# One transformer block with top-2 experts: gates applied by ScalarE and expert rows summed by accumulating scatters

## Chip, cores and metric

One core of a Trainium2 chip runs the whole program in one launch. The metric is the device time of the program in microseconds; a time stands for the median of several executions. The engines are TensorE (PE, matmuls; PEld is its weight load), VectorE (DVE), ScalarE (ACT), GpSimd (POOL) and SyncE (SP, which only issues DMAs here). GpSimd issues the indirect DMAs, whose row numbers lie in a tile.

## What is computed

All data are float32. The input makes 4096 tokens (16 sequences of 256) of 256 features. Three stages follow.

```
h = tokens(x)                                   # 16 x 256 x 256, from a state-space kernel
h = h + attention(layernorm(h))                 # 16 heads of 16, per sequence
y = layernorm(h)
probs = softmax(y @ router_w + router_b)        # 16 experts
vals, idx = top_k(probs, 2);  vals /= sum(vals) + 1e-9
pos = running count of the token's expert; within = pos < 640      # capacity
row = expert_mlp[idx](y) * vals * within        # silu(y@wg) * (y@wu) @ wd, width 352
h = h + y + mlp_shared(y) + row[first] + row[second]
```

The reference gives an expert 640 places; a pair (token, expert) beyond them adds nothing. The last line's `y` and the sums go to the output.

## The kernel before

The program has three stages, each with its own block of engine programs; at the end of a block all engines meet. Inside a block each engine runs its instructions in the order in which the code gives them, and waits on semaphores.

**Stage one** (`make_tokens`) makes the tokens and writes them to DRAM. SyncE also clears `pair_rows_scratch`, a DRAM tensor with a row for each of the 8192 pairs, with four DMAs from the tile `zero`.

**Stage two** (`attend`) is a software pipeline over the sequences, `for c in LOOPS` with eight steps `i` in each. The tail of the pipeline for sequence `u = c - 2`: VectorE adds the projection to `h_tok` (L974) and takes statistics (L878, L883); GpSimd adds epsilon (L686), takes the power -0.5 (L687), subtracts the mean (L701) and multiplies (L704) to get `y`; SyncE stores `y` to `y_scratch`; TensorE transposes it (L1050), ScalarE copies it to `y_t` (L824), and TensorE multiplies by the router's weights. In the last iteration ScalarE and VectorE also split the shared MLP's weights (L864, L1034). A split makes a high part by a rounded copy on ScalarE and a low part, whole minus high, on VectorE; a product then takes three matmuls (high times high, low times high, high times low). The class `Router` turns the logits into the two experts of a token, the place in the expert's list, and the gate, for four sequences at a time, three groups inside stage two (`ROUTE`) and the last (`TAIL`) in stage three. The expert lists come from products of selection rows (L1453, L1455, made by GpSimd and VectorE) on TensorE (L1468). `indices` turns the summed table into two lists of row numbers, `pair_of` (the pair's row) and `row_of` (the token's row).

**Stage three** (`experts`) runs 25 units: four blocks of the shared MLP (4, 4, 4 and 2 tiles of 128 tokens), 16 experts with five tiles of 128 places each, and five more shared blocks (4, 4, 4, 4 and 2 tiles). TensorE runs gate and up products of unit i (L1670), then the down product of unit i - 1 (L1701). ScalarE: `x_high` (L1735 from `y_t`, L1732 for experts), silu (L1789), high half of the hidden rows (L1744). VectorE: `x_low` (L1815), product (L1889), low half (L1823), and for shared blocks the addition to `h_tok` (L1923). The expert's output goes from PSUM to `yb` (ScalarE, L1768) and from there by an indirect DMA, five per expert, into `pair_rows_scratch` (L1939). The expert's input comes by five indirect gathers from `y_scratch` into `xg` (L1932). GpSimd's order is: gathers of experts 0 to 2, then for each n the gathers of expert n + 3 and the scatters of expert n:

```python
for n in range(E):
    if n + 3 < E:
        fetch(n + 3)
    send(n)
```

After the last scatter SyncE reads the pair rows back, 32 DMAs of 256 KB, one for each tile. Each tile is combined: gate times row, added to `h_tok`, for both pairs. VectorE does the upper 16 tiles (L1842, two per tile), placed among its work for the last four shared blocks; GpSimd does the lower 16 (L1958, L1961, L1962). SyncE stores finished tiles to the output.

## Time and profile before

| | us |
|---|---|
| median of 3 executions | 923.39 (922.7 to 933.41) |
| profiled execution, its own time | 929.31 |
| span of its instructions | 927.6 |

The mean granted clock of TensorE was 0.914 of full speed. Busy shares of the span: matmuls 87%, weight loads 75%, VectorE 69%, GpSimd 56%, ScalarE 49%. Times inside the program are microseconds from the span's start. Stage one ends near 116, stage two near 519.5; the experts' units lie between 579 and 863, and the tail behind them. An engine's busy share says little by itself: each stage has its own limit, and what counts is the wait that ends last there.

### The profile page before, as it was taken

How to read it: one execution, taken by the hardware profiler on the slowest of the kernel's cores; microseconds unless marked ns; L12 is line 12 of the kernel's file. 1: busy time of each engine (PE TensorE's matmuls, PEld its weight loads, DVE VectorE, ACT ScalarE, POOL GpSimd, SP SyncE). 2: the span in 40 equal slices, each digit the busy share in tenths (PEclk: the TensorE clock that was granted, in tenths of full speed). 3: DMA queues.
4: the chain of work that ended last, by engine and by line, in shares of the span. 5: the costliest groups of instructions: out<-in, count | busy, mean ns of one | idle time of the engine just before them, and what ended most of it. 6: DMA issues, size and time to landing. Idle time of an engine off the chain costs nothing. (4 is left out here: it accounts for less than half of the span.)

```text
span 927.6 us, 19439 instructions
## 1 busy us (share of the span) xinstructions
PE 803.4 (87%) x7195; PEld 695.9 (75%) x7195; DVE 642.5 (69%) x1310; ACT 451.2 (49%) x941; POOL 518.1 (56%) x700
## 2 busy tenths in 40 slices
PE   3245448999999999999897699999999999999977
PEld 3245447767777677777665578999999999999767
DVE  6999545688888988888744586664654645643697
ACT  4111121476766666666553223555655655554321
POOL 1999132335454446664575844346656656633795
PEclk9566675699999999999988799999999999999999
DMA  9532369675666566555220301343354444411565
GB/s 318 199 69 48 70 140 180 80 98 83 99 105 100 82 100 88 83 83 82 49 72 12 105 1 58 104 147 126 127 168 133 129 161 132 150 65 52 171 200 197
DMA packets 94820, 103.53 MB, mean 112 GB/s; under 512 B 26280, under 2 KB 81160, under 8 KB 94728
## 3 DMA queue, kind: packets, MB, share of 16 engines
q1 hardware_dynamic: 86616, 80.92, 39.4%
q0 software_dynamic: 7680, 20.98, 7.0%
q8 instruction: 58, 0.95, 0.5%
q10 hardware_dynamic: 432, 0.39, 0.2%
q14 instruction: 34, 0.28, 0.1%
HBM read 45.02 MB, written 31.46 MB: 82 GB/s over the span
## 5 line engine op out<-in xcount | busy, mean ns | idle before, releaser
L1670 PE MATMUL bank<-xt,split 128*128 128x320 f32 (+5 forms) x1476 | 251.1, 327 | 14.4 <-DVE hf L1889 8.1
L1670 PEld LDWEIGHTS bank<-xt,split 128*128 128x128 f32 (+1 forms) x1476 | 224.9, 182 | 29.7 <-DVE hf L1889 9.8
L916 DVE TENSOR_REDUCE mx<-bank 128x2 f32<-128x512 f32 x256 | 164.6, 685 | 43.6 <-PE bank L1078 43.2
L1889 DVE TENSOR_TENSOR hf<-bank,sg 128x320 f32<-128x320 f32 (+5 forms) x123 | 63.6, 517 | 142.9 <-ACT sg L1789 140.8
L849 ACT ACTIVATE pr<-bank 128x512 f32<-128x512 f32 x256 | 139.7, 598 | 42.2 <-PE bank L1082 41.1
L1939 POOL DMA_INDIRECT pair_rows_scratch<-yb,pair_of x80 | 78.4, 980 | 93.7 <-ACT yb L1768 74.5
L1701 PE MATMUL bank<-split,hid 128*128 128x256 f32 (+1 forms) x1008 | 126.1, 284 | 0.7 <-DVE h_tok L1923 0.7
L1701 PEld LDWEIGHTS bank<-split,hid 128*128 128x128 f32 (+1 forms) x1008 | 122.9, 191 | 1.5 <-issue 0.9
L1932 POOL DMA_INDIRECT xg<-y_scratch,row_of x80 | 92.1, 1151 | 54.4 <-issue 23.5
L1789 ACT ACTIVATE sg<-bank 128x320 f32<-128x320 f32 (+5 forms) x123 | 56.7, 461 | 129.2 <-PE bank L1670 126.3
L1078 PE MATMUL bank<-split 48*128 48x256 f32 x512 | 105.0, 322 | 14.9 <-DVE mx L916 9.7
L1078 PEld LDWEIGHTS bank<-split 48*128 48x128 f32 x512 | 74.2, 196 | 42.7 <-issue 17.5
L1082 PE MATMUL bank<-split 50*128 50x256 f32 x512 | 103.4, 318 | 1.6 <-ACT pr L849 1.6
L352 PE MATMUL bank<-w_pow,g_all 64*64 64x64 f32 x1024 | 39.4, 344 | 50.3 <-DVEq L278 50.3
L352 PEld LDWEIGHTS bank<-w_pow,g_all 64*64 64x64 f32 x1024 | 38.4, 247 | 51.4 <-issue 51.4
L1082 PEld LDWEIGHTS bank<-split 50*128 50x128 f32 x512 | 72.7, 193 | 4.6 <-ACT pr L849 3.4
L1744 ACT ACTIVATE hid<-hf 128x320 fp32r<-128x320 f32 (+5 forms) x123 | 60.1, 488 | 28.0 <-DVE hf L1889 28.0
L686 POOL TENSOR_TENSOR vare<-mv,eps 128x2 f32<-128x2 f32 x32 | 6.3, 197 | 118.5 <-DVE mv L883 118.5
L1098 PE MATMUL bank<-pr,va 128*32 128x256 f32 x1024 | 71.6, 399 | 0.1
L1823 DVE TENSOR_TENSOR hid<-hf,hid 128x320 fp32r<-128x320 f32 (+5 forms) x123 | 65.4, 532 | 3.0 <-ACT hid L1744 0.3
L1043 PE MATMUL bank<-xt,wqk 128*128 128x256 f32 x360 | 55.5, 309 | 2.8 <-DVE xt L900 2.1
L1043 PEld LDWEIGHTS bank<-xt,wqk 128*128 128x128 f32 x360 | 49.7, 210 | 7.3 <-issue 2.8
(215 smaller groups left out, 1351.0 us busy)
## 6 DMA issues: line engine op xcount, KB each, us to landing
split<-raw SPq DMA_DIRECT2D x189, 128.0 KB, 4.8
pair_rows_scratch<-zero SPq DMA_DIRECT2D x4, 2048.0 KB, 15.4
raw<-pair_rows_scratch SPq DMA_DIRECT2D x32, 256.0 KB, 3.0
raw<-in_L_ffn_w_gate_dram SPq DMA_DIRECT2D x16, 352.0 KB, 3.7
raw<-in_L_ffn_w_up_dram SPq DMA_DIRECT2D x16, 352.0 KB, 4.3
h_scratch<-h_out SPq DMA_DIRECT2D x32, 128.0 KB, 2.8
y_scratch<-y SPq DMA_DIRECT2D x16, 256.0 KB, 2.7
raw<-in_L_ffn_w_down_dram SPq DMA_DIRECT2D x16, 256.0 KB, 4.8
```

The source lines that it names most:

```text
L352: last = nc.tensor.matmul(psum[2 * b + s][64 * j:64 * j + 64, q * LB:(q + 1) * LB], g_all[h, r, :, :, g * GP + 2 * q + j].rearrange("p c a ...
L849: A_(pr[:, 2 * (i % 4) + k].rearrange("p t s -> p (t s)"), psum[S2B + k], ACT.Exp, scale=SCALE).then_inc(p_ready, 1)
L916: nc.vector.tensor_reduce(mx[:, :, 2 * j + k], psum[S1B + k].rearrange("p (t s) -> p t s", t=QT), AX.X, ALU.max).then_inc(s1_max, 1)
L1043: last = mm(out, l, r, start=(k == 0), stop=(k == len(pairs) - 1))
L1078: last1 = mm(psum[S1B + k][:, q * S:(q + 1) * S], qs(n1)[r, h1 + k, q * P:(q + 1) * P], ks(n1)[r, h1 + k], start=True, stop=True)
L1082: last2 = mm(psum[S2B + k][:, q * S:(q + 1) * S], ks(c)[r, h2 + k, q * P:(q + 1) * P], qs(c)[r, h2 + k], start=True, stop=True)
L1098: last = mm(psum[POB][32 * j:32 * j + 32, (g % 2) * S:(g % 2 + 1) * S], va[:, n % NV, kt, 17 * h:17 * h + 32], pr[:, h % 8, kt], start=(kt ...
L1670: last = mm(psum[bank + q % 2][0:FW[f], 0:cw], gu[:, l, dt, g, f * P:f * P + FW[f]], x_view(i, r)[:, dt, c0:c0 + cw], start=(m == 0), stop ...
L1701: last = mm(psum[DB + q % 2][:, (s % 2) * D:(s % 2 + 1) * D], hid[0:FW[f], i % 2, l, f, s * P:(s + 1) * P], dn[0:FW[f], r, f], start=(m == ...
L1823: TT(hid[0:FW[f], i % 2, 1, f, c0:c0 + cw], hf[0:FW[f], q % 2, 0:cw], hid[0:FW[f], i % 2, 0, f, c0:c0 + cw].bitcast(F32), ALU.subtract).th ...
L1932: G.indirect_dma_start(xg[:, n % 2, s], None, y_dram, bass.IndirectOffsetOnAxis(ap=row_of[:, NS * n + s:NS * n + s + 1], axis=0)).then_inc ...
L1939: G.indirect_dma_start(y2_dram, bass.IndirectOffsetOnAxis(ap=pair_of[:, NS * n + s:NS * n + s + 1], axis=0), yb[:, s], None).then_inc(sent ...
```

## The change

- An expert's rows are scaled by their gates when ScalarE takes them out of PSUM. For that a row of `y_scratch` has four numbers more (gate and expert number for both pairs), stored by SyncE from the tile `gate` once per group of four sequences. They come along with the gathered row; VectorE picks the one that belongs to the expert (`gates_of`, three operations over 128x5 per expert).
- The scatter adds its rows to `sum_scratch`, a row per token, with the DMA's own addition. Empty places go to rows behind the tokens. GpSimd waits before each expert's scatters until those of the expert before have landed, and before a gather until the gates of the expert that used the buffer have been read.
- One list of row numbers (`sum_row`) serves gather and scatter.
- SyncE reads the sums back in eight DMAs of 512 KB, the second half into the weights' split tile; VectorE adds them to `h_tok` two tiles at a time (`add_z`). GpSimd does no arithmetic there.
- Stage one clears `sum_scratch` and the rows of `y_scratch` behind the tokens instead of the pair rows.
- End of stage two: the shared weights are split one iteration and more earlier, piece by piece. The last sequence's `y` is made by VectorE (`last_y`, two operations over 256 columns) after GpSimd's root. ScalarE and VectorE split the first four tiles' `y_t` there (`first_x`), so stage three's first unit needs no split of its own.

```diff
@@ make_tokens, SyncE
-            for k in range(4):
-                sp.dma_start(pairs_v[k].rearrange("p (a d) -> p a d", d=512),
-                             zero[:].unsqueeze(1).to_broadcast([P, 8, 512])).then_inc(cleared, 16)
+            sp.dma_start(rows_v, zero[:, 0:rows_v.shape[2]].unsqueeze(1).to_broadcast(rows_v.shape)).then_inc(cleared, 16)
+            sp.dma_start(rest_v, zero[:].unsqueeze(1).to_broadcast(rest_v.shape)).then_inc(cleared, 16)
@@ attend, ScalarE
+                    for k in {(C - 1, 7): (0,), (C, 1): (1, 2)}.get((c, i), ()):
+                        act.wait_ge(sw_loaded, 64)
+                        whole, high, low = shared_w.pieces(0, *shared_w.shared())[k]
+                        A_(high, whole, ACT.Copy).then_inc(sw_high, 1)
                     if (c, i) == (C + 1, 3):
-                        act.wait_ge(sw_loaded, 64)
-                        for whole, high, low in shared_w.pieces(0, *shared_w.shared()):
-                            A_(high, whole, ACT.Copy).then_inc(sw_high, 1)
+                        high, low = shared_w.first_x()
+                        A_(high, y_t[:, :, 0:high.shape[2]], ACT.Copy).then_inc(first_hi, 1)
@@ attend, VectorE
+            def last_y():
+                dve.wait_ge(ln2_rstd, 1)
+                dve.wait_ge(yt_ps, C - 1)
+                dve.wait_ge(router.y_stored, 16 * (C - 1))
+                for t in range(QT):
+                    last = TS(y[:, t], h_tok[:, QT * (C - 1) + t], mv[:, 1, t, 0:1], rstd[:, 1, t:t + 1],
+                              ALU.subtract, ALU.mult)
+                    if t < QT - 1:
+                        ch.tick(last)
+                last.then_inc(y_ready, 1)
...
+                    if (c, i) == (C, 0):
+                        shared_low(0)
+                    if (c, i) == (C + 1, 1):
+                        shared_low(1)
+                        shared_low(2)
                     if (c, i) == (C + 1, 4):
-                        dve.wait_ge(sw_high, 3)
-                        for whole, high, low_ in shared_w.pieces(0, *shared_w.shared()):
-                            TT(low_, whole, high.bitcast(F32), ALU.subtract)
+                        last_y()
+                        high, low_ = shared_w.first_x()
+                        dve.wait_ge(first_hi, 1)
+                        TT(low_, y_t[:, :, 0:low_.shape[2]], high.bitcast(F32), ALU.subtract)
@@ experts, ScalarE
-                    A_(yb[:, 2 * j:2 * j + w].rearrange("p s d -> p (s d)"), psum[DB + q % 2][:, 0:w * D],
-                       ACT.Copy).then_inc(yb_ready, 1)
+                    for s in range(2 * j, min(2 * j + 2, NS)):
+                        last = A_(yb[:, s], psum[DB + q % 2][:, (s % 2) * D:(s % 2 + 1) * D], ACT.Copy,
+                                  scale=router.best[:, n % 2, s:s + 1])
+                    last.then_inc(yb_ready, 1)
@@ experts, VectorE
+            def gates_of(n):
+                dve.wait_ge(g_in[n % 2], 16 * NS * (n // 2 + 1))
...
+                STT(out=a, in0=at[:, :, 1], scalar=float(n - E), in1=at[:, :, 0], op0=ALU.is_equal,
+                    op1=ALU.mult).then_inc(gate_chain, 1)
+                STT(out=b, in0=at[:, :, 3], scalar=float(n - E), in1=at[:, :, 2], op0=ALU.is_equal,
+                    op1=ALU.mult).then_inc(gate_chain, 1)
+                dve.wait_ge(gate_chain, 2 * n + 2)
+                TT(both, a, b, ALU.add).then_inc(gated, 1)
+            def add_z(k):
+                if 2 * k % Z == 0:
+                    dve.wait_ge(z_in[2 * k // Z], 16)
+                ht = h_tok[:, 2 * k:2 * k + 2]
+                TT(ht, ht, z_tiles(2 * k, 2), ALU.add).then_inc(z_added, 1)
@@ experts, GpSimd
             def send(n):
+                if n:
+                    pool.wait_ge(sent[(n - 1) % 2], 16 * NS * ((n - 1) // 2 + 1))
                 for s in range(NS):
                     pool.wait_ge(yb_ready, R[unit_of(n)] * n + s // 2 + 1)
-                    G.indirect_dma_start(y2_dram,
-                                         bass.IndirectOffsetOnAxis(ap=pair_of[:, NS * n + s:NS * n + s + 1], axis=0),
-                                         yb[:, s], None).then_inc(sent[n % 2], 16)
+                    G.indirect_dma_start(sum_dram,
+                                         bass.IndirectOffsetOnAxis(ap=sum_row[:, NS * n + s:NS * n + s + 1], axis=0),
+                                         yb[:, s], None, compute_op=ALU.add).then_inc(sent[n % 2], 16)
@@ experts, SyncE
+            for k in range(T // Z):
+                sp.dma_start(z_tiles(Z * k, Z), sum_v[:, Z * k:Z * k + Z]).then_inc(z_in[k], 16)
```

How the instructions stand, at two places. VectorE at the end of stage two, before (`split<-raw` is the shared weights' low half):

```order
L974 TENSOR_TENSOR h_tok<-bank,h_tok 128x512
...
L878 BN_STATS bn<-h_tok 128x6 x2
L883 BN_AGGR mv<-bn 128x2 x2
L1474 TENSOR_TENSOR xg<-bank,xg 128x80
L1034 TENSOR_TENSOR split<-raw,split 128x1408
L1034 TENSOR_TENSOR split<-raw,split 128x512
L1034 TENSOR_TENSOR split<-raw,split 96x256
L502 UNCONDITIONAL_BRANCH
L1805 UNCONDITIONAL_BRANCH
L1815 TENSOR_TENSOR xt<-y_t,xt 128x1024
L1368 TENSOR_TENSOR xg<-xg,rb 128x128
```

The same place in the changed kernel:

```order
L955 TENSOR_TENSOR split<-raw,split 128x512
L955 TENSOR_TENSOR split<-raw,split 96x256
L1000 TENSOR_TENSOR h_tok<-bank,h_tok 128x512
...
L888 BN_STATS bn<-h_tok 128x6 x2
L893 BN_AGGR mv<-bn 128x2 x2
L1519 TENSOR_TENSOR xg<-bank,xg 128x80
L946 TENSOR_SCALAR y<-h_tok,mv,rstd 128x256 x2
L1066 TENSOR_TENSOR split<-y_t,split 128x1024
L502 UNCONDITIONAL_BRANCH
L1857 UNCONDITIONAL_BRANCH
L1404 TENSOR_TENSOR xg<-xg,rb 128x128
```

The weights' low halves moved ahead of the statistics (the widest an iteration earlier still), the making of `y` came in, and the first tokens' low half crossed the boundary of the stages (the two branches).

VectorE in the tail, one shared block and the start of the next, before:

```order
L1815 TENSOR_TENSOR xt<-y_t,xt 128x1024
L1842 SCALAR_TENSOR_TENSOR h_tok<-raw,gate,h_tok 128x256 x2
L1889 TENSOR_TENSOR hf<-bank,sg 96x512
L1823 TENSOR_TENSOR hid<-hf,hid 128x512
L1842 SCALAR_TENSOR_TENSOR h_tok<-raw,gate,h_tok 128x256 x4
L1823 TENSOR_TENSOR hid<-hf,hid 96x512
L1923 TENSOR_TENSOR h_tok<-bank,h_tok 128x512 x2
```

and in the changed kernel:

```order
L1867 TENSOR_TENSOR xt<-y_t,xt 128x1024
L1905 TENSOR_TENSOR h_tok<-h_tok,raw 128x512
L1949 TENSOR_TENSOR hf<-bank,sg 96x512
L1875 TENSOR_TENSOR hid<-hf,hid 128x512
L1905 TENSOR_TENSOR h_tok<-h_tok,raw 128x512 x2
L1875 TENSOR_TENSOR hid<-hf,hid 96x512
L1986 TENSOR_TENSOR h_tok<-bank,h_tok 128x512 x2
```

Two narrow operations with a gate gave way to one wide addition, in the same places.

## Rows read from the trace of the kernel before

**Rows 1.** Expert period, tail: us, busy PE, PEld, DVE, ACT, POOL, clock, DMA share, GB/s.

```profile
731.15:748.14 16.99, 16.99 (x130) 16.98 (x129) 9.25 (x18) 9.80 (x21) 10.91 (x11) 1.00 0.45 142
...
863.52:927.60 64.08, 52.57 (x306) 45.08 (x306) 54.40 (x71) 16.54 (x29) 48.65 (x48) 0.95 0.60 197
```

**Rows 2.** Chain that ended last, in order of time: start, us, what.

```profile
560.31 2.79 PE bank L1670 x12
...
571.46 4.27 PE bank L1701 x36
...
851.92 5.33 PE bank L1701 x45
...
924.26 0.69 DVE h_tok L1923
```

**Rows 3.** Timeline, end of attention and start of stage three: start, us, engine, line.

```profile
500.03 0.72 POOL L687 TENSOR_TENSOR rstd<-vare,half 128x2 f32<-128x2 f32 x1
...
507.52 0.69 DVE L974 TENSOR_TENSOR h_tok<-bank,h_tok 128x512 f32<-128x512 f32 x1 [0.28 <-PE bank L1043]
...
510.65 0.20 POOL L686 TENSOR_TENSOR vare<-mv,eps 128x2 f32<-128x2 f32 x1 [1.38 <-DVE mv L883]
510.71 2.55 DVE L1034 TENSOR_TENSOR split<-raw,split 128x1408 fp32r<-128x1408 f32 x3
510.93 1.97 POOL L687 TENSOR_TENSOR rstd<-vare,half 128x2 f32<-128x2 f32 x1
...
514.24 1.04 POOL L704 TENSOR_TENSOR y<-y,rstd 128x512 f32<-128x512 f32 x1
...
519.54 1.06 ACT L1735 ACTIVATE xt<-y_t 128x1024 fp32r<-128x1024 f32 x1 [0.29 <-PEq L502]
...
520.63 1.23 DVE L1815 TENSOR_TENSOR xt<-y_t,xt 128x1024 fp32r<-128x1024 f32 x1 [7.37 <-ACT xt L1735]
...
522.00 7.48 PE L1670 MATMUL bank<-xt,split 128*128 128x512 f32 x24 [2.98 <-DVE xt L1815]
...
542.12 0.71 POOL L1455 TENSOR_SCALAR yb<-xg,column,ids 128x80 f32<-128x80 f32 x1
...
545.89 1.01 PE L1468 MATMUL bank<-yb 128*128 128x80 f32 x8
```

**Rows 4.** Groups of instructions, 440 to 928 us: busy us, mean ns.

```profile
L1842 DVE SCALAR_TENSOR_TENSOR h_tok<-raw,gate,h_tok 128x256 f32<-128x256 f32 x32 | 26.6, 831 | 0.8
...
L1834 DVE TENSOR_TENSOR split<-raw,split 128x512 fp32r<-128x512 f32 x16 | 10.9, 680 | 0.0
...
L1768 ACT ACTIVATE yb<-bank 128x256 f32<-128x256 f32 x16 | 6.2, 385 | 7.5 <-PE bank L1701 7.5
```

**Rows 5.** GpSimd's issues in one expert's period, and all scatters (min/median/max ns).

```profile
721.35 1.68 POOL L1932 DMA_INDIRECT xg<-y_scratch,row_of  x1 [0.30 <-issue]
...
728.87 1.00 POOL L1939 DMA_INDIRECT pair_rows_scratch<-yb,pair_of  x1 [3.34 <-ACT yb L1768]
...
735.30 0.99 POOL L1932 DMA_INDIRECT xg<-y_scratch,row_of  x1 [0.30 <-issue]
...
L1939 POOL DMA_INDIRECT pair_rows_scratch<-yb,pair_of x80: 969/974/1002, 610.0 to 860.5; - x80
```

**Rows 6.** Timeline where the experts end.

```profile
854.49 0.60 ACT L1768 ACTIVATE yb<-bank 128x512 f32<-128x512 f32 x1 [1.94 <-DMA pair_rows_scratch<-yb,pair_of]
...
862.96 22.58 SPq L1991 DMA_DIRECT2D raw<-pair_rows_scratch  x17
```

**Rows 7.** DMA issues: KB each, median us from issue to landing.

```profile
out_dram<-h_tok SPq DMA_DIRECT2D x7, 512.0 KB, 4.0
xg<-y_scratch,row_of POOLq DMA_INDIRECT x80, 3.5
pair_rows_scratch<-yb,pair_of POOLq DMA_INDIRECT x80, 2.4
```

**Rows 8.** Instructions that write the attention's normalized rows (min/median/max ns).

```profile
L935 DVE TENSOR_SCALAR xn<-h_tok,mv,rstd x6: 399/410/1355, 121.1 to 135.8; 128x256 f32<-128x256 f32 x6
```

More of the change, by code:

```diff
@@ L1347, in constants @@
         done(G.tensor_copy(self.em, em))
-        done(G.tensor_copy(self.first[:], first))
+        done(G.tensor_copy(self.nobody, nobody))
         done(G.tensor_copy(self.iota_p, ip))
@@ L1538, in pieces, with experts @@
                 (rdn[0:r, f], dn[0:r, 0, f], dn[0:r, 1, f])]
-def experts(nc, weights, router, ident, psum, h_tok, y_t, y_dram, y2_dram, out):
+def experts(nc, weights, router, ident, psum, h_tok, y_t, y_dram, sum_dram, out):
     E, D, F, CAP = weights.E, weights.D, weights.F, router.CAP
@@ L2035, in vision_tower_block @@
                    weights)
-        experts(nc, weights, router, ident, psum, h_tok, y_t, y_dram, y2_dram, out)
+        experts(nc, weights, router, ident, psum, h_tok, y_t, y_dram, sum_dram, out)
 _INS = ['x', 'L0_tok_log_dt', 'L0_tok_inv_A_real', 'L0_tok_A_imag', 'L0_tok_B_ri', 'L0_attn_W_qkv', 'L0_attn_b_qkv',
```

188 lines of the change are left out of this document (96 added, 92 removed).

## Prediction

> **What bounds the kernel now.** I read the stretches first, then the chain of waits, then the timeline at the two places where the chain leaves TensorE. In the experts' stage TensorE has no idle time: one expert's period is 16.99 us, all of it matmuls, with VectorE at 9.25 us and GpSimd's DMA issues at 10.91 [rows 1]. Nothing that VectorE, ScalarE or GpSimd do there shows in the time as long as each stays under 17 us. From 863.52 us it is otherwise: in 64.08 us TensorE has 52.57 us of matmuls and VectorE 54.40 us of work, and the chain runs through VectorE, mostly its combining line L1842, down to the last addition at 924.26 [rows 1, 2]. The third place is the end of attention, 507 to 522 us, where a serial chain goes from VectorE's sum over GpSimd's normalization to TensorE, and after the boundary between the stages once more through ScalarE and VectorE (the split of the first tokens) before TensorE starts at 522.00 [rows 3]. So the change is worth what it takes from the tail and from this hand-over, less what it puts into the 17 us period.
>
> **The tail.** Removed: 32 operations of L1842 (26.6 us on VectorE), and all GpSimd arithmetic beside them [rows 4]. Added: 16 additions over 512 columns with both inputs in SBUF; the same kind took 0.68 us (L1834) [rows 4], so 10.9 us. VectorE's load falls from 54.4 to about 54.4 - 26.6 + 10.9 = 38.7 us, and TensorE becomes the bound. Its work from 863.52 on, counted from rows at full clock [rows 2]: three blocks of four tiles with three gate/up groups of 2.79 us each, 25.1; the gate/up of the last block, of two tiles, half of 8.4, 4.2; four down products of 4.27, 17.1; the last one half of that, 2.1. That is 48.5 us, to 912.0. Behind it come the last addition (0.69) and what now stands between the last addition's end, 924.95, and the span's end, 927.6: 2.65 us for the last store. End: 915.4 instead of 927.6, a gain of **12.2 us** if nothing new is late. Per four-tile block VectorE then has about 9.9 us (three products 2.1, three low halves 2.1, the token split 1.23, two additions of 0.69, 4.5 new additions 3.1) against TensorE's 12.6, so it follows.
>
> What is late next is the accumulating scatter. Its landing appears in no trace so far. From below it is that of the plain scatter, 2.4 us; from above I put the plain gather's 3.5 us on top, a read of the row before the write: 5.9 [rows 7]. I take 2 us more than now, a little over the middle. The Trainium skill, "DMA: Bandwidth & Descriptors", Rules for kernel authors, says that an accumulate reads its destination first and writes it later with nothing holding the bytes in between, so that an earlier one has to be waited for; no row here shows an accumulate. The issue on GpSimd takes 0.97 to 1.00 us now; from below the same, from above a gather's and a scatter's issue together, 0.99 + 1.00 = 1.99 [rows 5]. I take +0.2 us, near the plain form, since the indices and the rows are the same.
> This bites once on the path, at experts 14 and 15, whose down products lie only 8 us apart. ScalarE's first copy of expert 15 already waited for the scatter of 14 and began at 854.49 [rows 6]. It moves by 2 + 5 x 0.2 = 3.0 us to 857.5, and takes 0.75 instead of 0.60 us (two scaled copies, 0.385 each [rows 4], overlapping a little). TensorE wants that bank for the third group of the down product at about 856.2 (it begins at 851.92 and a group takes 2.13, half of 4.27); now the bank is free at 855.1, then at 858.25: a stall of 2.1 us. With the bounds: 0 to 7.5 us. The eight loads of sums (512 KB each) then begin about 6 us later than 862.96, at 869; one of this size lands in 4.0 us [rows 7], at 873. VectorE wants the first at about 872.5, and TensorE is then inside a down product of 4.27 us, which hides a microsecond or two. The others are wanted every 4.2 us and arrive sooner at the tail's present rate of 197 GB/s [rows 1]: 2.7 us each. I add 0.6 us for VectorE and TensorE getting out of step. Tail: 12.2 - 2.1 - 0.6 = **9.5 us gained**.
>
> **The hand-over.** Two low halves of the shared weights (L1034's pieces of 512 and 256 columns, 0.68 us by a like operation [rows 4] and some 0.4 for the half as wide) now stand before the sum L974 at 507.52; VectorE had 0.28 us idle there [rows 3], so the sum is 0.9 later. One copy of indices more adds 0.2. GpSimd's variance starts at 511.75 instead of 510.65. Its root takes 0.72 us as at 500.03, not 1.97: the long one lay beside VectorE's L1034, which has moved away [rows 3]. The Trainium skill, "SBUF — State Buffer", Who interferes with whom, says that a VectorE instruction with two SBUF inputs contends with a GpSimd instruction that reads SBUF; this pair agrees, and by it the last token split, which now runs beside GpSimd's residual addition, would stretch that addition to some 2.5 us, still short of the router product's end. Then VectorE itself normalizes: two operations of about 0.41 us [rows 8], done at 513.7, where GpSimd's two passes ended at 515.3 [rows 3]. Gain 1.6 us. Transposes, copy and router product follow as before, so the boundary falls at 517.9 instead of 519.5. Behind it ScalarE's and VectorE's split of the first four tiles, from 519.54 to 521.87, is no longer waited for; it was done ahead, in ScalarE's and VectorE's gaps. TensorE starts at 518.0 instead of 522.00: **4.0 us gained**. Until about 543 VectorE's router chain sets the pace; it starts at once as well and moves by 3.8 to 4.0. GpSimd's selection rows start only 1.6 us earlier, but lose stalls beside the split; they ended at 542.83, and TensorE took the last of them at 545.89 [rows 3], 3.1 us later, enough for the difference of 2.4.
>
> **What costs nothing.** Each expert gets three tiny VectorE operations and two waits (about 0.7 us beside 9.25), in an idle gap of 1.3 us before the next product. ScalarE's five scaled copies take 5 x 0.385 = 1.9 us in all in place of three wider ones, a few tenths more beside 9.80 [rows 1, 4]. Without that cover each microsecond would count 16 times. GpSimd's gather now waits for the gates, set at about 734.6 in the period shown; it began at 735.30 [rows 5], so the cover is 0.7 us, with 3 us of idle behind it. Queued behind this wait is the scatter, needed only 11 us later. The gates' stores (three in attention, one ahead of the third expert's weights) and the sums' clearing lie on SyncE's queue beside work with microseconds to spare; the clearing shrinks from 8.4 MB to 5.5 MB and nobody waits for it. The gathers carry 1,040 bytes instead of 1,024.
>
> **The sum.** 929.31 us, the profiled execution's own time, less 9.5 and 4.0, is 915.8. That execution lies 5.9 us above the median of the runs shown; by the median, 923.39 - 13.5 = **909.9 us**.
>
> **The rivals.**
> *The scatter's issue becomes the bound (slower).* GpSimd's period is 10.91 us busy plus ten gaps of 0.30, 13.9 of 16.99 [rows 1, 5]. Each scatter issue may grow by 0.62 us before the period passes 17. What exceeds is saved up first: expert k's last scatter is issued by 735.0 and lands at 736.4; its first was issued at 728.87, right behind ScalarE's copy, and the next copy into that buffer comes one period after it, at about 745.0 [rows 5]: 8.5 us of slack. With an issue of s us the loss is 13 x (13.9 + 5(s - 0.97) - 17.0) - 8.5; it eats the whole gain at s = 1.9, a little under the upper bound. At 2.3 us, between this and the longest gather beside VectorE plus a scatter, 1.68 + 0.97, it is 38 us: **948 us**. For it: the gather stretches to 1.68 us [rows 5]. Against: in 80 issues the scatter never left 0.97 to 1.00 [rows 5]. Chance 0.06; another 0.07 for s between 1.9 and 2.2, 921 to 941 us.
> *The tail gives only half, or the hand-over nothing.* If the scatter lands and is issued at the upper bounds, the stall is 7.5 us, and the sums come as much later, so VectorE holds TensorE in one more place: the tail gives 1 to 4, with 4.0 from the hand-over 5 to 8, and the time is **915 to 918**. If GpSimd's selection rows or another wait takes the place of the split, the hand-over gives 1 and the time is 913. Chance 0.17 for ending above 915.
> *More than I count.* No stall at all and both gains in full: 16.2 us, 907.2. TensorE also ran its first 24 matmuls after 522 in 7.48 us, where the same two groups take 5.58 later on [rows 2, 3], after an idle of 2.98; with that idle gone the clock may rise sooner, up to 1.9 us, and the tail's last down product may gain in the same way. Then **903 to 905**. Chance 0.13 for below 905.
> *The change does not do what it says* cannot be for the arithmetic; what may fail is that VectorE remains the bound in the tail, since its order is in line: that is the second rival.
>
> **Chances and range.** Forecast, 905 to 915: 0.57. Above 915 up to 921: 0.17. 921 to 941: 0.07. Above: 0.06. Below 905: 0.13. A measurement of this kernel tells some 2% from no change, 18.5 us, so faster means below 904.9 and slower above 941.9: 0.13, 0.81 and 0.06. The range 903 to 921 leaves out the two slow cases and a little below.
>
> **What the new profile would show.** Right: a last addition within a few microseconds of TensorE's last matmul, TensorE without gaps over 1 us from 865 on, 0.68 us for each new addition, TensorE's first expert-stage matmul near 518, the period of 17.0 us unchanged, and 2 to 3 us of idle on TensorE or ScalarE before the third group of expert 15. Wrong: a scatter issue over 1.6 us, an expert period over 17.1, VectorE waiting for loads of sums more than once, or the normalization ending after 514.5.

## The result and the profile after

| | before | changed |
|---|---|---|
| median, same chip (4 executions each) | 928.4 (922.7 to 934.6) | 915.13 (913.63 to 917.72) |
| ratio of the times | | 0.9855, 95% 0.9811 to 0.9899 |
| profiled execution, its own time / span | 929.31 / 927.6 | 913.92 / 912.2 |
| mean granted clock of TensorE | 0.914 | 0.920 |

The changed kernel is 13.3 us faster by the medians, 15.4 between the profiled executions; a gain of 13.5 was forecast, and a time of 909.9. The ratio is clear of 1, but within the 2% that the forecast counted as no change. In each further comparison below the kernel before ran again on the same chip, with a median between 927.9 and 929.3. The changed kernel itself ran again only beside the last experiments (916.47); elsewhere a difference to its 915.13 is one between chips, and the stretches below are the better evidence.

To see where the time went I cut every trace at four starts that each kernel has: T, TensorE's last transposes of an attention output (503.59 us before); E, its first matmul of expert 0; S1, that of the shared block behind the last expert; S2, that of the block after it, where the tail begins. The tail ends with the span. The numbers are differences of start times in the timeline, in us.

| | 0 to T | T to E | E to S1 | S1 to S2 | tail |
|---|---|---|---|---|---|
| before | 503.59 | 75.63 | 269.74 | 14.56 | 64.08 |
| changed | 500.68 | 71.43 | 268.59 | 19.81 | 51.69 |
| before, again | 503.40 | 75.72 | 269.73 | 14.56 | 64.19 |
| changed, again | 502.51 | 72.58 | 268.42 | 19.76 | 51.63 |

T to E gives 4.2 us and the tail 12.4, and the piece between the last expert and the tail takes 5.25 back; 2.9 us lie ahead of T and 1.15 among the experts. The windows of the changed kernel at these places (times from the span's start, length, then busy time and count of PE, PEld, DVE, ACT, POOL, granted clock, DMA share, GB/s) answer to [rows 1]:

```profile
500.20:514.64 14.44, 10.18 (x49) 9.20 (x49) 9.21 (x29) 3.02 (x6) 9.75 (x12) 0.61 0.15 39
572.11:840.78 268.67, 268.42 (x1996) 267.83 (x1997) 153.46 (x336) 161.91 (x359) 187.52 (x141) 1.00 0.59 127
840.78:860.51 19.73, 15.56 (x83) 12.99 (x81) 3.25 (x5) 5.85 (x12) 13.46 (x10) 0.91 0.50 58
860.51:912.20 51.69, 48.34 (x306) 42.49 (x306) 33.88 (x55) 16.07 (x29) 1.33 (x1) 1.00 0.53 166
```

Read the last row beside the tail's row of before. TensorE does the same 306 matmuls in 48.34 us without a gap between them; the other 3.35 us are the last addition and the last store. VectorE is busy 33.88 us, not 54.40. GpSimd has only the end of its last scatter (1.33 us). In the experts' stretch TensorE has no gap, as before.

The chain of waits of the changed kernel, from the last expert to the end (start, us, what), answers to [rows 2]:

```profile
839.28 1.55 POOL sum_scratch L2005
840.83 0.30 issue
841.13 1.55 POOL sum_scratch L2005
...
844.84 1.55 POOL sum_scratch L2005
846.40 0.31 issue
846.70 3.70 DMA sum_scratch<-yb,sum_row
...
850.50 0.85 ACT yb L1820 x2
851.35 0.04 issue
851.39 2.28 PE bank L1751 x9
853.67 6.13 PE bank L1720 x24
859.81 0.70 issue
860.51 8.55 PE bank L1720 x36
869.06 4.26 PE bank L1751 x36
...
902.65 6.21 PE bank L1751 x54
908.86 0.02 issue
908.88 0.69 DVE h_tok L1986
```

It goes through GpSimd's scatters of expert 14 and the landing of the last one to ScalarE's first copy of expert 15, and only then to TensorE. From 860.51 to 908.86 it is TensorE without a break. In the kernel before the same stretch of the chain was VectorE's for the most part, L1842.

The scatter itself, all 80 of them, shows both of its new prices (ns, min/median/max; landing in us); [rows 5] and [rows 7] had 0.97 us and 2.4 us:

```profile
L2005 POOL DMA_INDIRECT sum_scratch<-yb,sum_row x80: 1549/1557/2318, 601.6 to 859.5; - x80
DMA to landing us min/median/max: 3.5/3.8/4.9
```

What follows on TensorE, in its timeline (start, us, count, in brackets the idle time before and what ended it):

```profile
843.50 4.43 PE L1751 MATMUL bank<-split,hid 128*128 128x256 f32 x36
851.39 2.28 PE L1751 MATMUL bank<-split,hid 128*128 128x256 f32 x9 [3.47 <-ACT yb L1820]
853.47 6.33 PE L1720 MATMUL bank<-xt,split 128*128 128x512 f32 x24
```

The 5.25 us are three things: 3.47 us idle; nine matmuls in 2.28 us that take 1.07 at full clock (5.33 for 45 in [rows 2]), so 1.2 us at half the clock (granted 0.51 from 851.39 to 853.47); and 24 matmuls in 6.33 us against 5.75 before, 0.6 us (granted 0.89).

The hand-over in the changed kernel's timeline, which answers to [rows 3]:

```profile
508.62 0.72 POOL L691 TENSOR_TENSOR rstd<-vare,half 128x2 f32<-128x2 f32 x1
509.46 0.24 DVE L1519 TENSOR_TENSOR xg<-bank,xg 128x80 f32<-128x80 f32 x1 [1.20 <-PE bank L1513]
509.62 0.73 DVE L946 TENSOR_SCALAR y<-h_tok,mv,rstd 128x256 f32<-128x256 f32 x2
510.41 1.12 PE L1082 MATMUL bank<-ident,y 128*128 128x128 f32 x4 [0.98 <-DVE y L946]
510.43 2.17 POOL L753 TENSOR_TENSOR h_tok<-h_tok,y 128x512 f32<-128x512 f32 x1 [1.09 <-DVE y L946]
514.64 8.42 PE L1720 MATMUL bank<-split 128*128 128x512 f32 x24 [0.54 <-PEq L502]
```

VectorE's two operations stand where GpSimd's two passes were, and TensorE starts the shared blocks 0.54 us after it is allowed to, not 2.98. But its first 24 matmuls take 8.42 us, not 7.48.

### The profile page after: what moved, and what is told of

It is laid out like the page before. It is cut to its first block and busy times, and to the rows that moved or that the text cites. A ratio compares the mean times of both kernels' runs of the same rounds, so it can differ in the third digit from the quotient of the medians.

```text
span 912.2 us, 19462 instructions
## 1 busy us (share of the span) xinstructions
PE 800.3 (88%) x7195; PEld 692.9 (76%) x7195; DVE 627.2 (69%) x1345; ACT 459.2 (50%) x973; POOL 509.1 (56%) x650
## 5 line engine op out<-in xcount | busy, mean ns | idle before, releaser
L1720 PE MATMUL bank<-xt,split 128*128 128x320 f32 (+4 forms) x1440 | 237.4, 322 | 2.8 <-DVE xt L1863 1.4
L1720 PEld LDWEIGHTS bank<-xt,split 128*128 128x128 f32 (+1 forms) x1440 | 215.8, 179 | 14.8 <-issue 3.7
L2005 POOL DMA_INDIRECT sum_scratch<-yb,sum_row x80 | 127.3, 1591 | 55.8 <-ACT yb L1820 36.6
L1996 POOL DMA_INDIRECT xg<-y_scratch,sum_row x80 | 86.3, 1079 | 55.5 <-issue 19.8
L1110 PE MATMUL bank<-split 48*128 48x256 f32 x512 | 103.1, 316 | 15.3 <-DVE mx L926 9.7
L1110 PEld LDWEIGHTS bank<-split 48*128 48x128 f32 x512 | 72.2, 191 | 43.1 <-DVE mx L926 17.4
L1820 ACT ACTIVATE yb<-bank,best 128x256 f32<-128x256 f32 x80 | 34.4, 473 | 40.1 <-PE bank L1751 33.9
```

The lines of the kernel that those rows point to most:

```text
L1110: last1 = mm(psum[S1B + k][:, q * S:(q + 1) * S], qs(n1)[r, h1 + k, q * P:(q + 1) * P], ks(n1)[r, h1 + k], start=True, stop=True)
L1720: last = mm(psum[bank + q % 2][0:FW[f], 0:cw], gu[:, l, dt, g, f * P:f * P + FW[f]], x_view(i, r)[:, dt, c0:c0 + cw], start=(m == 0), stop ...
L1996: G.indirect_dma_start(xg[:, n % 2, s], None, y_dram, bass.IndirectOffsetOnAxis(ap=sum_row[:, NS * n + s:NS * n + s + 1], axis=0)).then_in ...
L2005: G.indirect_dma_start(sum_dram, bass.IndirectOffsetOnAxis(ap=sum_row[:, NS * n + s:NS * n + s + 1], axis=0), yb[:, s], None, compute_op=A ...
```

## The experiments

### Which operations made the tail long

The prediction took VectorE's 32 combining operations (26.6 us) for the cause. Two kernels cut one engine's combining to a single column each and leave the other's whole. The number of instructions stays in both.

```diff
# without GpSimd's combining (kernel before)
+                ht, rows = ht[:, 0:1], rows[:, :, 0:1]
-                link(G.tensor_tensor(rows, rows, gate[:, :, t:t + 1].to_broadcast([P, 2, D]), ALU.mult))
+                link(G.tensor_tensor(rows, rows, gate[:, :, t:t + 1].to_broadcast([P, 2, 1]), ALU.mult))
# without VectorE's combining (kernel before)
-                    STT(out=ht, in0=yg[:, k, m], scalar=gate[:, m, t:t + 1], in1=ht, op0=ALU.mult,
+                    STT(out=ht[:, 0:1], in0=yg[:, k, m, 0:1], scalar=gate[:, m, t:t + 1], in1=ht[:, 0:1], op0=ALU.mult,
```

> The kernel before with GpSimd's combining of the lower 16 tiles cut to one column; the other 255 columns of those tiles lack the experts' part. It asks why the tail took 64 us. My theory of the prediction: VectorE's own 32 combining operations (26.6 us) bind it, so without GpSimd's arithmetic the tail stays over 60 us. Rival: it is the two engines beside each other that stretch VectorE's work (27.8 us of its other work in the tail before, 23.0 us for the same work in the changed kernel); then VectorE's busy time falls by about 5 us or more and the tail with it, to 56 to 59 us.

> The kernel before with VectorE's combining of the upper 16 tiles cut to one column; the other 255 columns of those tiles lack the experts' part. GpSimd combines its 16 tiles in full. My theory: with 32 small operations of some 0.1 us in place of 0.83 each, VectorE is at about 31 us, TensorE binds, and the tail is 52 to 54 us, unless GpSimd itself ends last: it was busy 48.65 of the 64.08 us, from the arrival of the first pair rows on, so the end cannot come before about 55 us. I expect 55 us. Rival: VectorE's waits for GpSimd's tiles or for the loads of pair rows (32 loads of 256 KB) bind; then the tail stays at 58 us or more although both engines have less to do.

| | time | ratio to before | tail |
|---|---|---|---|
| without GpSimd's combining | 915.42 | 0.985 (0.9784 to 0.9916) | 52.72 |
| without VectorE's combining | 925.21 | 0.9937 (0.9897 to 0.9977) | 61.38 |

The theory of the prediction fell. With VectorE's instructions all in place the tail is 52.72 us, within 1.1 of the changed kernel's and shorter than the 56 to 59 of the rival. With VectorE's combining cut to one column and GpSimd's kept it is still 61.38: the 32 instructions that remain take 0.70 us each and not the 0.1 expected, so they still fill 22.4 us of VectorE's time. No run here takes these instructions away altogether and leaves GpSimd's. The tails as windows, of the kernel without GpSimd's combining and of the one without VectorE's:

```profile
866.58:919.30 52.72, 48.70 (x306) 42.60 (x306) 39.27 (x71) 16.21 (x29) 15.63 (x48) 0.99 0.74 240
```

```profile
860.92:922.30 61.38, 51.84 (x306) 45.09 (x306) 50.11 (x71) 16.33 (x29) 45.11 (x48) 0.93 0.64 206
```

VectorE's 71 instructions take 39.27 us where they took 54.40. The groups of instructions in the tail (busy us, mean ns) say which ones shrank. First the kernel without GpSimd's combining, then the one without VectorE's:

```profile
L1842 DVE SCALAR_TENSOR_TENSOR h_tok<-raw,gate,h_tok 128x256 f32<-128x256 f32 x32 | 15.4, 482 | 0.8
L1889 DVE TENSOR_TENSOR hf<-bank,sg 128x512 f32<-128x512 f32 x6 | 4.2, 692 | 7.2 <-ACT sg L1789 7.2
L1823 DVE TENSOR_TENSOR hid<-hf,hid 96x512 fp32r<-96x512 f32 x4 | 2.8, 690 | 0.2
L1815 DVE TENSOR_TENSOR xt<-y_t,xt 128x1024 fp32r<-128x1024 f32 x2 | 2.4, 1224 | 0.3 <-ACT xt L1735 0.2
```

```profile
L1842 DVE SCALAR_TENSOR_TENSOR h_tok<-raw,gate,h_tok 128x1 f32<-128x1 f32 x32 | 22.4, 699 | 0.8
L1889 DVE TENSOR_TENSOR hf<-bank,sg 128x512 f32<-128x512 f32 x6 | 4.1, 687 | 3.8 <-ACT sg L1789 3.7
L1815 DVE TENSOR_TENSOR xt<-y_t,xt 128x1024 fp32r<-128x1024 f32 x2 | 3.8, 1908 | 0.0
L1823 DVE TENSOR_TENSOR hid<-hf,hid 96x512 fp32r<-96x512 f32 x4 | 3.6, 890 | 0.2
```

An operation over 256 columns takes 482 ns with GpSimd quiet, 831 beside its arithmetic [rows 4]; one over a single column takes 699 ns beside it. So 0.35 of the 831 ns, and most of the 699, are not the operation's own: it waits for something that GpSimd holds. The token split (L1815) goes from 1224 to 1908 ns and the low half (L1823) from 690 to 890. L1889, which has one input in PSUM, stays at 0.69 us in both. The Trainium skill, "SBUF — State Buffer", Who interferes with whom, says that a VectorE instruction with two SBUF inputs contends with a GpSimd instruction that reads SBUF, and that the later of the two blocks fully until the other has finished, while one with at most one SBUF input does not contend outside the two-port modes. By that rule, the trace agrees: the three groups that stretch have two SBUF inputs, the one that doesn't has one.

The counter-test puts arithmetic on GpSimd back into the changed kernel, behind its last scatter, on a tile that nobody uses any more:

```diff
+            link = Chain(pool, pool_chain).link
...
+            unused = xg[:, 0, 0:2, 0:D]
+            for k in range(30):
+                link(G.tensor_tensor(unused, unused, unused, ALU.add))
```

> The changed kernel with 30 additions of 128x512 by GpSimd on an unused tile behind its last scatter, some 40 us of work that nothing waits for. The work of all other engines is the same. It asks whether GpSimd's arithmetic, as such, stretches VectorE's work in the tail, as the last run without GpSimd's combining suggests (VectorE 39.3 instead of 54.4 us busy with the same instructions). My theory now: it does. VectorE's busy time in the tail rises from 33.9 us to 41 to 46, mostly in the operations that have both inputs in SBUF, while those with an input in PSUM keep their 0.68 us; TensorE, with 48.4 us of matmuls, remains the bound for the most part, and the tail goes from 51.7 to 52 to 55 us. Rival: in the kernel before it was the sharing of h_tok and of the loaded rows that made VectorE slow, not the arithmetic; then nothing changes here.

The time was 923.44 us (0.9943 of before, 0.9911 to 0.9975) and the tail 60.41 us. The direction is that of my new theory; the size is well over its 52 to 55. Its tail, four of its groups, and two groups of the changed kernel to compare:

```profile
862.89:923.30 60.41, 52.45 (x306) 45.19 (x306) 51.12 (x55) 16.41 (x29) 41.87 (x31) 0.93 0.45 143
```

```profile
L1906 DVE TENSOR_TENSOR h_tok<-h_tok,raw 128x512 f32<-128x512 f32 x8 | 11.3, 1440 | 0.0
L1906 DVE TENSOR_TENSOR h_tok<-h_tok,split 128x512 f32<-128x512 f32 x8 | 8.7, 1120 | 0.0
L1987 DVE TENSOR_TENSOR h_tok<-bank,h_tok 128x512 f32<-128x512 f32 x9 | 5.9, 680 | 4.6 <-PE bank L1752 4.6
L1950 DVE TENSOR_TENSOR hf<-bank,sg 128x512 f32<-128x512 f32 x6 | 4.1, 678 | 1.4 <-ACT sg L1842 1.4
```

```profile
L1905 DVE TENSOR_TENSOR h_tok<-h_tok,raw 128x512 f32<-128x512 f32 x8 | 5.2, 682 | 0.0
L1986 DVE TENSOR_TENSOR h_tok<-bank,h_tok 128x512 f32<-128x512 f32 x9 | 5.9, 682 | 3.1 <-PE bank L1751 3.1
```

Both kinds of addition write `h_tok` and cover 512 columns. The one with both inputs in SBUF goes from 682 ns to 1440 and 1120, the one that reads PSUM stays at 680. Work of 41.9 us that nothing waits for costs VectorE 17.2 us and the tail 8.7; by the medians of the two kernels side by side it is 7.0 (923.44 against 916.47). GpSimd's additions end at 907.04, 16 us before the span does, so they do not end last themselves; the chain of waits goes through VectorE, whose operations with two SBUF inputs (L1906 and the low half L1876) make up over a third of it. Sharing of data is excluded, since the tile is nobody's.

### What the accumulating scatter costs

One kernel keeps everything and scatters plainly; two others take away only what the last expert waits for.

```diff
# scatter without addition
-                                         yb[:, s], None, compute_op=ALU.add).then_inc(sent[n % 2], 16)
+                                         yb[:, s], None).then_inc(sent[n % 2], 16)
# last rows elsewhere: expert 15's rows lie in the buffer of expert 14's gathered rows
+        def rows_at(n, s):
+            return xg[:, 0, s, 0:D] if n == E - 1 else yb[:, s]
-                        if n:
+                        if 0 < n < E - 1:
                             act.wait_ge(sent[(n - 1) % 2], 16 * NS * ((n - 1) // 2 + 1))
# last rows elsewhere, later adds: also
-                            upto = min(T // 2 * (FT * (i - LAST - 2) + j) // (FT * (NU - LAST - 2) - 3), T // 2)
+                            upto = min(T // 2 * max(FT * (i - LAST - 2) + j - 1, 0) // (FT * (NU - LAST - 2) - 4), T // 2)
```

> The changed kernel with plain scatters in place of accumulating ones; of a token's two rows only the later is kept, so one of the two is left out of the sum. Everything else stays, the waits too. My theory: the addition is what made the issue longer (0.97 to 1.55 us) and the landing later (2.4 to 3.8 us). Then issues are 0.97 us and landings 2.4 us, the copy of the last expert comes 5 x 0.58 + 1.4 = 4.3 us earlier, TensorE's wait there goes from 3.5 to under 0.5 us, and the time is 3.5 to 5 us under the changed kernel's, about 911. The expert period stays at 17.0, as GpSimd was under it in both. Rival: the longer issue comes from the rows (1,040 bytes apart in the gather, two streams of waits) and not from the addition; then the issue stays near 1.5 us and the time within 1 us of 915.

> The changed kernel, but ScalarE puts the rows of the last expert (15) where the gathered rows of expert 14 were, so that it needs no longer wait until the scatters of expert 14 have landed; GpSimd still waits for them before it scatters those of 15. My theory: the 5.34 us which the stretch between the last expert and the tail gained (14.39 to 19.73) are TensorE waiting for that copy, plus a lower clock after it. Then TensorE has no gap over 1 us between the down products of 14 and 15, the stretch falls by about 4.5 us, the tail of 51.7 us stays, and the time is 4 to 5 us under that of the changed kernel: about 910.5 where that has 915. Rival: the waiting is only passed on, since the scatters of 15 land no earlier and the sums come back no earlier; VectorE then waits for the first sums and the time stays at 914 to 916, with the idle time in the tail.

> The changed kernel with the last expert's rows where expert 14's gathered rows were (as in the run before with that edit alone) and with the first additions of sums one step later in VectorE's order, two in each of the remaining eight steps. My theory: in that earlier run TensorE lost 0.46 us and VectorE waited 4.17 us for the first sums; with this the stretch behind the last expert is 14.5 us, the tail 51.7 us, no wait over 0.1 us for the sums, and the time 0.8 us under the run with the one edit, 5.3 under the changed kernel: about 909.5 to 910. Rival: the additions, now 2 in each step, put VectorE behind TensorE later in the tail, near its end, and the tail is 52 to 54 us.

| | time | ratio to before | S1 to S2 | tail |
|---|---|---|---|---|
| scatter without addition | 907.6 | 0.9768 (0.9726 to 0.9809) | 14.69 | 51.67 |
| last rows elsewhere | 910.66 | 0.9798 (0.9769 to 0.9827) | 14.51 | 52.47 |
| the same, later adds | 911.26 | 0.9824 (0.979 to 0.9857) | 14.56 | 51.71 |

The issue's length comes from the addition: the plain scatter is back at 0.97 us and lands in 2.4, all else being equal.

```profile
L2005 POOL DMA_INDIRECT sum_scratch<-yb,sum_row x80: 967/972/1147, 598.3 to 850.3; - x80
DMA to landing us min/median/max: 2.4/2.4/3.6
```

The time is 7.5 us under the changed kernel's, 2.5 more than I expected. S1 to S2 gives 5.1 of them, and the stretches from T on no more than 5.7 in all; in its profile the rest lies ahead of T (497.95 us), where it has the changed kernel's instructions.

A second place for 128x5x256 numbers does the same for that stretch without touching the scatter: 14.51 us, no idle time. It is the buffer whose gathered rows are no longer needed by then, so it takes no memory. The rival was partly right too: the scatters of expert 15 begin only when those of 14 have landed, the first sums come at 869.98, and VectorE stood 4.17 us in front of them:

```profile
870.08 0.69 DVE L1908 TENSOR_TENSOR h_tok<-h_tok,raw 128x512 f32<-128x512 f32 x1 [4.17 <-DMA raw<-sum_scratch]
```

TensorE lost 0.46 us by it, and the tail is 0.8 longer. With the additions one step later the tail is 51.71 and TensorE has no gap over 0.7 us from S1 to the end; VectorE still waited 1.8 us for the first sums, not under 0.1 as expected, without effect on TensorE. The medians of the two can't be told apart. The stretches say that the last one is the best form of the change, 5.2 us shorter from S1 on than the changed kernel; by the medians both are 4 to 4.5 us under its 915.13. GpSimd's own wait between the scatters of two experts was left in, since two experts can add to the same row; no run shows what it costs.

### How near the scatter's issue is to being the bound

```diff
                     pool.wait_ge(yb_ready, R[unit_of(n)] * n + s // 2 + 1)
+                    link(G.memset(router.ids[:], 0.0))
+                    link(G.memset(router.column[:], 0.0))
```

> The changed kernel with two small clears of unused tiles by GpSimd ahead of each of its 80 scatter issues. It asks how far the scatter's issue is from being the bound: in the changed kernel GpSimd waits 1.17 us in each expert's period of 17.01 us. The two clears should take some 0.6 us together with their waits on each other, 3.0 us per expert. My theory, the one by which the prediction priced its slow rival: what exceeds 1.17 us is first taken from the slack between a scatter's landing and the next copy into the same buffer, and then each expert is longer by it: 13 x (3.0 - 1.17) - 8.5 = 15 us over the changed kernel's time (by the length that the clears really have, e each: 13 x (5e - 1.17) - 8.5). Rival: GpSimd's gathers are issued three experts ahead and give way, and the period stays at 17.0; then the time rises by no more than the 3 us at the last two experts.

The time was 929.5 us, 14.4 over the changed kernel's 915.13 and all that the change had brought. Its timeline of GpSimd:

```profile
738.79 1.63 POOL L2008 DMA_INDIRECT sum_scratch<-yb,sum_row  x1 [0.28 <-POOL column L2007]
739.83 0.75 POOL L2006 MEMSET ids<- 128x64 f32 x1
740.64 0.15 POOL L2007 MEMSET column<- 128x64 f32 x1
741.07 1.59 POOL L2008 DMA_INDIRECT sum_scratch<-yb,sum_row  x1 [0.28 <-POOL column L2007]
```

From one scatter to the next it is 2.28 us, 1.86 in the changed kernel: each pair of clears costs 0.42 us, not 0.6, since the first clear begins before the issue's row has ended. Per expert that is 2.1 us, 0.93 over the 1.17 that GpSimd waits. The first scatters of two experts in a row lay 17.70 to 18.72 us apart (twelve distances, mean 18.26), 1.25 over the period of 17.01. TensorE waited for ScalarE's `yb` 11 times, 9.4 us in all, and the nine matmuls behind each wait took 1.33 us where their share is 1.07. E to S1 grew by 12.3 us and S1 to S2 by 2.8, some 15 us. The medians say 14.4, or 13.0 against the changed kernel's 916.47 beside it; the profiled execution took 937.25 us, and what it has above that lies ahead of T (508.40 us). So GpSimd's period becomes the bound once its waiting is used up, and the rival (the gathers give way) is out. The 15 us agree with my expectation only because errors cancel: by the formula with the clears' real 0.42 us it would be 13 x 0.93 - 8.5 = 3.6, and with the measured excess 13 x 1.25 - 8.5 = 7.8. The slack of 8.5 us was read off plain scatters, which land 7.5 us after the first issue. The accumulating ones land 4 x 1.86 + 1.55 + 3.8 = 12.8 us after it, which leaves at most 4.2 of a period; with the clears it is 4 x 2.28 + 1.6 + 3.8 = 14.5, which leaves 2.5. TensorE's first wait for `yb` came with the third expert (644.95 us, 0.24 us), so the slack was used up within two periods.

### The hand-over from attention

```diff
# hand-over as before: last_y(), first_x() and the early split of the shared weights undone in the changed kernel
# hand-over alone: the same three put into the kernel before
# x split as before: of the three only this undone
             if i == 0:
-                return weights.first_x()[part]
...
+            x_high(0, 0)
             router.exponentials(act, TAIL)
...
+            x_low(0, 0)
```

> The changed kernel with the end of attention as it was: GpSimd normalizes the last sequence, the shared weights are split in one go near the end, and the first four tiles are split after the boundary. My theory: the hand-over (503.1 to 522.0 before, 500.2 to 514.6 changed) is worth 4.5 us; the stretch is 18.9 us again and the time 4 to 4.5 us over the changed kernel's, about 919.5. Rival: part of the 4.46 us was the clock or the run; then only 1 to 3 us come back and TensorE starts the shared blocks 16 to 17 us after the start of that stretch.

> The kernel before with the rearranged end of attention alone; combining, scatters and gates are as before. My theory: it gives 4 to 4.5 us by itself, time ratio to the kernel before 0.995, the stretch to the first matmul of the shared blocks 14.5 instead of 18.9 us, the tail 64 us as before. Rival: it gives nothing by itself, because GpSimd's selection rows and VectorE's router chain hold TensorE until about 543 us in either form; then the stretch gains 4.5 us and the next one (57.2 us) loses as much, ratio 1.000.

> The changed kernel with one third of the rearranged end of attention undone: the first four tiles are split after the boundary again, while VectorE still normalizes the last sequence and the shared weights are still split early. From TensorE's last transposes of the attention output to its first matmul of the shared blocks it was 18.41 us before and 13.96 us changed. My theory: the split after the boundary is worth 2.4 us of the 4.45 and the normalization 2.0, so this stretch is 16.4 us and TensorE's idle time ahead of the first matmul is 3.0 us instead of 0.5. The time is 2 to 4 us over the changed kernel's, depending on whether the first expert then runs at the lower clock (8.8 instead of 7.3 us for its first 48 matmuls, as in both kernels that had the old end). Rival: the split hides behind another wait at the boundary, and the stretch stays at 14 to 14.5 us; then the normalization alone was the gain.

| | time | ratio to before | T to first shared matmul | T to E | E to S1 |
|---|---|---|---|---|---|
| before / changed | | | 18.41 / 13.96 | 75.63 / 71.43 | 269.74 / 268.59 |
| hand-over as before | 920.23 | 0.9894 (0.9861 to 0.9926) | 19.31 | 75.93 | 269.92 |
| hand-over alone | 922.84 | 0.993 (0.9901 to 0.9959) | 14.25 | 72.30 | 268.27 |
| x split as before | 919.42 | 0.9913 (0.9882 to 0.9945) | 17.16 | 73.48 | 268.59 |

The hand-over gives its gain in either kernel. The old end has T to E between 75.6 and 75.9 us in all five profiles that have it, the new one between 70.9 and 72.6 in eight: the means are 75.70 and 71.96, a gain of 3.7 us. So the rival of the hand-over alone, that the router's chain and the selection rows would hold TensorE until 543 us anyway, is out. Of the 3.7, the split of the first four tiles is 0.9 to 1.5 and the normalization with the earlier weights the rest. There is one profile without that split, 73.48 us, against a mean of 71.96. In it the transposes at T take 1.10 us instead of 0.66, so TensorE is at its lower clock there; three profiles of the new end have that too, and they lie at 72.55 to 72.58, which gives the 0.9. In front of the first shared matmul the same split is 2.4 us against these three (17.16 against 14.72), up to 3.7 against the others, and 2.98 us of TensorE's idle time are back, as expected. The stretch itself was expected at 16.4 and not at 17.16. The difference between 2.4 and 0.9 is in good part the clock:

```profile
513.43 7.33 PE L1711 MATMUL bank<-xt,split 128*128 128x512 f32 x24 [2.98 <-DVE xt L1859]
```

These 24 matmuls take 7.33 us behind the idle time and 8.04 to 8.44 without it: starting earlier, TensorE does more of them at the lower clock, and 1.1 of the 2.4 us is paid back (8.43 or 8.44 us in those three). For the first 48 matmuls of expert 0 it goes the other way: 8.8 us in four of the five profiles with the old end (before, before again, the hand-over as before, without GpSimd's combining), 7.3 in the fifth (without VectorE's combining) and in all with the new end. That is the 1.2 to 1.5 us of E to S1. Why it falls so is open.

### Whose the start of attention is

Ahead of T the change has only small things (what stage one clears, the stores of the gates, the first of the early splits) and none between 160 and 205 us on TensorE, yet the first two profiles differ by 2.9 us at T, and at the first transposes of an attention output already by 4.1 (203.93 and 199.79). Both kernels ran once more as they are.

> The changed kernel once more, unchanged. It asks whether the clock between 160 and 205 us, at the start of attention, where the change has no instruction, belongs to the kernel or to the execution: it was 0.81 in the profile before and 0.89 in that of the changed kernel, and with it TensorE's first transposes of an attention output began at 203.9 and 199.8 us. Theory: it belongs to the execution; here it may be either. Rival: it belongs to the kernel; then 0.89 and 199.8 us again. The time 915 us.

> The kernel before once more, unchanged, for the same question: by the theory that the clock at the start of attention belongs to the execution it may be 0.81 or 0.89 here; by the rival it is 0.81 again and the first transposes begin at 203 to 204 us, and some 4 us of the gain come from there. Ratio to the kernel before 1.00.

The times were 916.47 (0.9849, 0.9787 to 0.9911) and 929.51 (1.0001, 0.9961 to 1.0041). The same window in the changed kernel, in its second profile and in the second of before:

```profile
160.00:205.00 45.00, 43.31 (x402) 31.30 (x401) 35.09 (x67) 28.78 (x58) 17.12 (x47) 0.89 0.72 95
```

```profile
160.00:205.00 45.00, 43.07 (x364) 31.54 (x362) 32.25 (x63) 25.70 (x52) 14.17 (x43) 0.80 0.69 91
```

```profile
160.00:205.00 45.00, 43.06 (x370) 31.33 (x369) 32.63 (x63) 26.27 (x54) 13.85 (x44) 0.81 0.69 91
```

The granted clock there is 0.89 in one execution of the changed kernel and 0.80 in the other, and the transposes begin at 204.53 us (199.79 in the first). So it belongs to the execution. Of the 4.7 us between these two, 1.8 are left at T. Between the two profiles with like clocks, before again and changed again, the difference is 12.7 us, and it is all in the stretches: 0.9 ahead of T, 3.1 from T to E, 1.3 from E to S1, -5.2 from S1 to S2, 12.6 in the tail.

## Why the prediction was right, and where it was wrong

**The total.** The gain came as forecast, 13.5 us against 13.3. The time did not: 909.9 was counted from a median of 923.39 for the kernel before, which gave 928.4 beside the changed one, and 915.13 lies in the part from 915 to 921, to which the forecast gave 0.17, just above the 905 to 915 with 0.57. That the gain agrees is partly luck. By the two profiles with like clocks it is 12.7 us. The piece with experts 14 and 15 took 5.2 where the stall and the 0.6 behind it were to take 2.7, and the hand-over gave 3.1 of 4.0; 0.4 more from the tail, 1.3 among the experts and 0.9 ahead of T, the last two without a term, made up for part of it.

**The tail.** The size held: 12.2 us gross was forecast and 12.4 came, with TensorE's work at 48.3 us (48.5 forecast), 0.68 us for each new addition and 2.6 us behind the last one. The reason did not hold. The step "VectorE's load falls by 26.6 us" took the durations of a trace for the cost of the operations. 32 combining operations cost 15.4 us when GpSimd is quiet, and VectorE's whole load of before 39.3 us, under TensorE's 48.7. What held TensorE was VectorE's waiting for GpSimd's arithmetic, which the prediction removed "beside" the 32 and priced at nothing. The forecast for VectorE, 38.7 us, was 4.8 too high for the same reason: the low halves and splits that stay shrank as well. The total came out because TensorE becomes the bound by either account. It would have misled anybody who had kept GpSimd's half and lightened VectorE's: the nearest runs are the 61.38 us with one column each, and the 60.41 us with VectorE's sixteen new additions beside arithmetic of GpSimd. The warning stood in [rows 4]: L1842 took 831 ns for 256 columns, and L1834 680 ns for 512.

**The stall at experts 14 and 15** is the step that was too small: 2.1 us with a range of 0 to 7.5, measured 5.25. The issue grew by 0.58 us where I took 0.2, five times; the landing by 1.4 where I took 2. Together 4.3 instead of 3.0, an idle time of 3.47. The rest, 1.8 us, is the lower clock that TensorE gets after such a gap, which the step didn't have at all. Behind it the step of 0.6 us for VectorE and TensorE out of step was not needed: no addition waited for its sums in the changed kernel.

**The hand-over.** 4.0 us by the first matmul of the shared blocks, 3.8 to 4.0 from there on. Measured: 4.45 and 3.7 (mean of eight against mean of five). The root took 0.72 us, the residual addition stretched to 2.17 where some 2.5 was forecast, and the normalization took the two operations of VectorE, after a wait for the list rows (509.46) that was not in the sum. The 2.4 for the split of the first tiles holds in front of the first shared matmul only; at E it is 0.9 to 1.5. That TensorE's clock might rise sooner with the idle time gone was listed as a possible gain of 1.9 us; it went the other way, 7.48 to 8.42.

**What was to cost nothing** cost nothing: the period is 17.01 us, and TensorE never waits in it. But the cover was thinner than written. Of 3.34 us of GpSimd's idle time per period [rows 5] 1.17 are left, and 0.42 us more per scatter cost 13 to 15 us. The rival by which the issue becomes the bound was given 0.06 with its decision at 1.9 us; the issue came at 1.55. That the whole gain is gone near 1.9 is about right (1.55 + 0.42 = 1.97), but by two errors that cancel. The period passes 17 at some 0.8 us of growth and not at 0.62, as the gathers take 5.2 us per expert instead of 6.0; and of the 8.5 us of slack no more than 4.2 could be there.

## What to carry to other kernels

A VectorE duration read beside busy GpSimd arithmetic is not a price: compare it with the same operation elsewhere, or with one that reads PSUM, before it is put into a sum. Work of GpSimd that reads SBUF can cost the kernel time even if nothing waits for it, so it is worth testing whether giving half of VectorE's SBUF additions to GpSimd loses more than it shifts; no run here has VectorE do all of the old combining. When a transfer gets slower, look first at the last two iterations of the loop that feeds it, where the distance between them shrinks; a buffer that has just gone out of use is enough for the last one.

## What the runs showed of the hardware

- An indirect scatter of 128 rows of 1 KB that adds to its destination: issue 1.55 us against 0.97, landing 3.8 us against 2.4. 
- A VectorE operation over one column with its inputs in SBUF takes 0.70 us on average while GpSimd computes on SBUF; over 256 columns it takes 0.48 alone.
- After 3.47 us of idle time TensorE did nine matmuls in 2.28 us that take 1.07 at full clock, so at 1.2 GHz and not 2.4; the granted clock there was 0.51.
- The granted clock between 160 and 205 us was 0.80 or 0.89 in two executions of one kernel; the transposes at its end came at 204.53 or 199.79 us, and 1.8 us of that was left at T.
